# A gated cross-attention and feed-forward block on one core: the first chunk's order of work, and the softmax denominator's correction kept in PSUM

**Profile.** How to read it: one execution, slowest core, us unless ns; L and a number is a source line. 1 busy time by engine, 2 the same in 40 slices (tenths; PEclk the granted TensorE clock), 3 DMA queues, 4 the chain that set the end, 5 groups by cost and what they waited for, 6 DMA issues and landing times.

```text
span 199.4 us, 3387 instructions
## 1 busy us (share of the span) xinstructions
PE 176.8 (89%) x1239; PEld 132.1 (66%) x1239; DVE 134.3 (67%) x281; ACT 122.6 (62%) x219; POOL 82.3 (41%) x110
## 2 busy tenths in 40 slices
PE   6999887236989989999999999999999999898992
PEld 5567526134556876487687964876879649675991
DVE  2789997850265892877499938774999277935524
ACT  3361697007479988743569977535699771439721
POOL 3539887496002619135808160358081700710000
PEclk9999999955999999999999999999999999999997
DMA  6998000000006000000100000001000000000002
GB/s 170 267 330 244 0 2 5 0 0 2 0 0 213 1 0 3 26 26 0 54 2 2 0 3 26 30 0 53 2 3 0 0 30 26 28 27 0 3 0 105
DMA packets 10026, 8.38 MB, mean 42 GB/s; under 512 B 3181, under 2 KB 9738, under 8 KB 10010
## 3 DMA queue, kind: packets, MB, share of 16 engines
q1 hardware_dynamic: 9554, 8.03, 12.9%
q10 hardware_dynamic: 456, 0.14, 0.5%
HBM read 6.07 MB, written 2.10 MB: 41 GB/s over the span
## 4 chain that ended last, share of the span: by engine, by line
PE 55%; DVE 24%; ACT 9%; issue 4%; DMA 4%; POOL 2%; SPq 1%; DVEq 0%
PE ps L1103 13%; PE ps L1083 6%; PE ps L904 6%; PE ps L1087 6%; PE ps L1031 5%; PE ps L1057 4%; DMA wfc_sb<-in_L_ffn_W_fc 4%; DVE shifted L696 3%; PE ps L895 3%; DVE row_max L702 3%; PE ps L1094 2%; PE ps L1020 2%; PE ps L1040 2%; DVE den_fix L708 2%; DVE oT L714 2%
## 5 line engine op out<-in xcount | busy, mean ns | idle before, releaser
L320 POOL TENSOR_TENSOR shifted<-shifted,row_max 128x512 f32<-128x512 f32 x32 | 32.8, 1043 | 44.5 <-DVE row_max L702 44.5
L1103 PE MATMUL ps<-wprojT,h_hi 128*128 128x288 f32 x128 | 36.4, 309 | 0.0
L1103 PE MATMUL ps<-wprojT,h_lo 128*128 128x288 f32 x128 | 34.6, 295 | 0.0
L742 DVE TENSOR_TENSOR h_lo<-ps,h_hi 128x512 fp32r<-128x512 f32 x32 | 22.1, 691 | 9.2 <-ACT h_hi L518 9.2
L513 ACT ACTIVATE ps<-ps,bias_cols,wscale 128x512 f32<-128x512 f32 x32 | 23.8, 745 | 4.9 <-PE ps L1094 4.9
L1103 PEld LDWEIGHTS ps<-wprojT,h_hi 128*128 128x128 f32 x128 | 24.1, 188 | 0.4
L1103 PEld LDWEIGHTS ps<-wprojT,h_lo 128*128 128x128 f32 x128 | 24.1, 188 | 0.2
L434 ACT ACTIVATE probsT<-ps 128x512 f32<-128x512 f32 x32 | 18.3, 596 | 9.0 <-PE ps L1031 8.8
L1083 PE MATMUL ps<-x2T_hi,wfcT 128*128 128x512 f32 x64 | 21.0, 418 | 0.6 <-DVE h_lo L742 0.6
L696 DVE TENSOR_TENSOR shifted<-ps,mask_neg 128x512 f32<-128x512 f32 x32 | 20.6, 683 | 0.1
L1031 PE MATMUL ps<-ident,shifted 128*128 128x128 f32 x128 | 18.8, 278 | 1.8 <-ACT probsT L434 0.8
(11 more groups left out here) (142 smaller groups left out, 326.6 us busy)
## 6 DMA issues: line engine op xcount, KB each, us to landing
wfc_sb<-in_L_ffn_W_fc SPq DMA_DIRECT2D x2, 512.0 KB, 7.0
wproj_sb<-in_L_ffn_W_proj SPq DMA_DIRECT2D x1, 1024.0 KB, 8.6
wproj_sb<-in_x SPq DMA_DIRECT2D x2, 512.0 KB, 4.4
out<-x_front SPq DMA_DIRECT2D x8, 128.0 KB, 1.7
out<-wproj_sb SPq DMA_DIRECT2D x8, 128.0 KB, 1.7
x_front<-in_x SPq DMA_DIRECT2D x2, 256.0 KB, 3.6
x_front<-in_x SPq DMA_DIRECT2D x1, 512.0 KB, 6.8
wk_sb<-in_L_xattn_Wk SPq DMA_DIRECT2D x1, 256.0 KB, 5.7
```

Of the source, the lines that this page charges most:

```text
L320: nc.gpsimd.tensor_tensor(scores, scores, row_max[:, u].unsqueeze(2).broadcast_to([P, HH, KC]), ALU.subtract)\
L742: nc.vector.tensor_tensor(h_lo[:, f], bank(key), h_hi[:, f].bitcast(F32), ALU.subtract)\
L1103: last = nc.tensor.matmul(dst[:, 0:DOWN], h[:, f, t * P:(t + 1) * P], wprojT[:, f], start=(f == 0 and n == 0), stop=(f == FC - 1 and n == ...
```

**Starting point.**

| | before |
|---|---|
| time, median of 3 runs | 201.7 us (201.7 to 202.46) |
| time of the profiled execution | 201.1 us |
| span of the profiled execution | 199.4 us |
| TensorE matmul (PE) busy | 176.8 us, 89% |
| VectorE (DVE) busy | 134.3 us, 67% |
| ScalarE (ACT) busy | 122.6 us, 62% |
| GpSimd (POOL) busy | 82.3 us, 41% |

**Reference program.**

```python
def fake_quant_weight(w):                      # 8 bits, one scale per tensor
    scale = max(abs(w)) / 127
    return clip(round(w / scale), -128, 127) * scale

def qat_lora_linear(x, W, b, A, B):
    return x @ fake_quant_weight(W).T + b + 2.0 * ((x @ A.T) @ B.T)

def attention(query, ctx, mask):
    q, k, v = heads(query @ Wq + bq), heads(ctx @ Wk + bk), heads(ctx @ Wv + bv)
    weights = softmax(q @ k.T / sqrt(16) + mask * -1e9)
    return merge_heads(weights @ v) @ Wo + bo

x = x + tanh(g_xattn) * attention(layernorm(x), ctx, mask)
h = gelu(qat_lora_linear(layernorm(x), W_fc, b_fc, A_fc, B_fc))   # exact gelu
x = x + tanh(g_ffn) * qat_lora_linear(h, W_proj, b_proj, A_proj, B_proj)
```

**Patch.** In the first chunk: VectorE subtracts A's low parts (`low_a`, which frees bank 7) and computes W_proj's scale behind `normalise(0, 1)`, ahead of the second layernorm; `low_a` stood behind that layernorm. GpSimd rounds W_proj only when the second layernorm's output is complete. TensorE transposes the first half of W_fc ahead of the projection's first part and the second half behind its last part, and transposes B_fc behind the second layernorm's output. ScalarE's evictions (copies from PSUM) stand in a new order to match, one conversion of W_proj stands ahead of `t1`, and its two reads stand behind the first and the fourth gelu. In all chunks: the product of the denominator and its guessed inverse is written back to the denominator's PSUM bank, not to the SBUF tile `den_fix`, and the last step of `normalise` reads it there; that step's signal is the bank's release.

```diff
@@ -155,7 +155,7 @@
         shifted = sb("shifted", [P, UNITS, T, 2, KC])
         row_max = sb("row_max", [P, UNITS, HH])
         probsT = sb("probsT", [P, KD, PAIRS, N])
-        den_ln, den_guess, den_fix = sb("den_ln", [P, N]), sb("den_guess", [P, N]), sb("den_fix", [P, N])
+        den_ln, den_guess = sb("den_ln", [P, N]), sb("den_guess", [P, N])
         oT = sb("oT", [P, KD, N])
         x2T_hi, x2T_lo = sb("x2T_hi", [P, KD, N], F32R), sb("x2T_lo", [P, KD, N], F32R)
         t1, t2 = sb("t1", [LR, N], F32R), sb("t2", [LR, N], F32R)
@@ -202,7 +202,7 @@
             ("stats_ready", "moments_ready", "var_eps_ready", "rstd_ready", "normed_ready"))
         minus_mean_ready, mean_off_ready = sem("minus_mean_ready"), sem("mean_off_ready")
         max_ready, shifted_ready = sem("max_ready"), sem("shifted_ready")
-        den_ln_ready, den_guessed, oT_ready = sem("den_ln_ready"), sem("den_guessed"), sem("oT_ready")
+        den_ln_ready, den_guessed, den_fixed = sem("den_ln_ready"), sem("den_guessed"), sem("den_fixed")
         x_bo_ready, x2_b_ready = sem("x_bo_ready"), sem("x2_b_ready")
         x2hi_ready, t1hi_ready = sem("x2hi_ready"), sem("t1hi_ready")
         hidden_ready, h_hi_ready = sem("hidden_ready"), sem("h_hi_ready")
@@ -361,6 +361,7 @@
                 for pair in range(2):
                     inverse_deviation(1, slice(2 * pair, 2 * pair + 2), nth(c, 2, pair))
                 if c == 0:
+                    pool.wait_ge(normed_ready[1], T)
                     for half in range(2):
                         round_weights(1, half, wproj_halves[half], wproj_rounded, wproj_clipped)
                     bproj_split()
@@ -439,7 +440,7 @@
                 nc.scalar.activation(den_ln[:], bank(key), ACT.Ln).then_inc(den_ln_ready, 1)
                 act.wait_ge(den_ln_ready, nth(c, KD, m))
                 if m == 1:
-                    act.wait_ge(oT_ready, nth(c, KD, 0))
+                    wait_read(act, ("den", c, 0))
                 nc.scalar.activation(den_guess[:], den_ln[:], ACT.Exp, scale=-1.0).then_inc(den_guessed, 1)
 
             def copy_t2(c, t):
@@ -542,13 +543,11 @@
                 unround_wfc(0)
                 guess_inverse(0, 1)
                 unround_wfc(1)
+                read_wfcT(0)
+                normalise_input(1, range(T))
                 gate_row(bproj_gated, 1)
-                normalise_input(1, range(T))
                 normed_transposed(1)
-                read_wfcT(0)
                 read_wfcT(1)
-                read_bfcT(0)
-                read_bfcT(1)
                 queries_out(1, 0)
 
             def attention_start(c):
@@ -599,8 +598,13 @@
                     key = ("x2T", c, k)
                     wait_full(act, key)
                     nc.scalar.activation(x2T_hi[:, k], bank(key), ACT.Copy).then_inc(x2hi_ready, 1)
+                if c == 0:
+                    read_bfcT(0)
+                    read_bfcT(1)
                 if c < LAST:
                     queries_out(c + 1, 1)
+                if c == 0:
+                    unround_wproj(0)
                 key = ("lora1", c)
                 wait_full(act, key)
                 if c == 0:
@@ -608,14 +612,12 @@
                 nc.scalar.activation(t1[:], bank(key)[0:LR], ACT.Copy, scale=lora_gain[:, 0:1]).then_inc(t1hi_ready, 1)
                 if c == 0:
                     act.preload_act_table(ACT.Gelu)
-                    unround_wproj(0)
                     unround_wproj(1)
-                    read_wprojT(0)
                 for f in range(FC):
                     gelu(c, f)
                     hidden_high(c, f)
-                    if c == 0 and f == 1:
-                        read_wprojT(1)
+                    if c == 0 and f in (0, 3):
+                        read_wprojT(f // 3)
                 if c < LAST:
                     act.preload_act_table_set(EXP_AND_LN)
             copy_t2(LAST, 0)
@@ -705,14 +707,14 @@
             def normalise(c, m):
                 den, o = ("den", c, m), ("o", c, m)
                 dve.wait_ge(den_guessed, nth(c, KD, m))
-                nc.vector.tensor_tensor(den_fix[:], bank(den), den_guess[:], ALU.mult).then_inc(freed(den), 1)
+                nc.vector.tensor_tensor(bank(den), bank(den), den_guess[:], ALU.mult).then_inc(den_fixed, 1)
                 wait_full(dve, o)
                 nc.vector.scalar_tensor_tensor(oT[:, m], bank(o), -1.0, den_guess[:], ALU.mult, ALU.mult)\
                     .then_inc(freed(o), 1)
-                wait_read(dve, den)
+                dve.wait_ge(den_fixed, nth(c, KD, m))
                 wait_read(dve, o)
-                nc.vector.scalar_tensor_tensor(oT[:, m], den_fix[:], 2.0, oT[:, m],
-                                               ALU.subtract, ALU.mult).then_inc(oT_ready, 1)
+                nc.vector.scalar_tensor_tensor(oT[:, m], bank(den), 2.0, oT[:, m], ALU.subtract, ALU.mult)\
+                    .then_inc(freed(den), 1)
 
             def gated_attention(c, pair):
                 key = ("proj", c, pair)
@@ -791,8 +793,9 @@
                 dve.wait_ge(x_loaded[1], 16)
                 layernorm_stats(0, 1, range(T))
                 layernorm_moments(0, range(T), 3)
+                normalise(0, 1)
+                low_a()
                 weight_scale(1)
-                normalise(0, 1)
 
             def attention_start(c):
                 row_maxima(c, 4)
@@ -838,7 +841,6 @@
                 layernorm_apply(1, c, (0, 1), nth(c, 2, 0))
                 layernorm_apply(1, c, (2, 3), nth(c, 2, 1))
                 if c == 0:
-                    low_a()
                     nc.vector.tensor_scalar(ffn_gain[:], wscale[:, 1:2], gates_tanh[:, 1:2], None, ALU.mult)
                 if c:
                     gated_ffn(c - 1, 2)
@@ -1050,7 +1052,7 @@
                 done(last, key)
 
             def project(c, m, pair):
-                pe.wait_ge(oT_ready, nth(c, KD, m))
+                wait_read(pe, ("den", c, m))
                 key = ("proj", c, pair)
                 dst = claim(key) if m == 0 else bank(key)
                 for t in (2 * pair, 2 * pair + 1):
@@ -1075,8 +1077,6 @@
             def up_high(c, f):
                 if c == 0 and f in (0, FC // 2):
                     wait_read(pe, ("wfcT", f // (FC // 2)))
-                if c == 0 and f == 0:
-                    wait_read(pe, ("bfcT", 1))
                 dst = claim(("up", c, f))
                 for k in range(KD):
                     pe.wait_ge(x2hi_ready, nth(c, KD, k))
@@ -1090,6 +1090,8 @@
             def up_lora(c, f):
                 if f == 0:
                     wait_read(pe, ("lora1", c))
+                    if c == 0:
+                        wait_read(pe, ("bfcT", 1))
                 key = ("up", c, f)
                 done(nc.tensor.matmul(bank(key), bfcT[:, f * P:(f + 1) * P], t1[:], start=False, stop=True), key)
 
@@ -1154,11 +1156,11 @@
                     scores(c + 1, 0)
                 for f in range(EARLY):
                     up_low(c, f)
-                if c == 0:
-                    transpose_wproj(0)
                 if c < LAST:
                     for f in range(EARLY):
                         up_lora(c, f)
+                if c == 0:
+                    transpose_wproj(0)
                 for f in range(EARLY, FC):
                     up_high(c, f)
                     up_low(c, f)
@@ -1166,9 +1168,9 @@
                         for early in range(EARLY):
                             up_lora(c, early)
                     up_lora(c, f)
-                    if c == 0 and f == 2:
+                    if c == 0 and f == 3:
                         transpose_wproj(1)
-                    if c < LAST and f == 4:
+                    if c < LAST and f == (4 if c else 5):
                         scores(c + 1, 1)
 
             def attention_first():
@@ -1195,15 +1197,13 @@
                 spread_wmax(1)
                 weighted_values(0, 1)
                 pe.wait_ge(wo_loaded, 16)
+                transpose_wfc(0)
                 for pair in range(2):
                     project(0, 0, pair)
-                transpose_wfc(0)
-                transpose_wfc(1)
                 for pair in range(2):
                     project(0, 1, pair)
+                transpose_wfc(1)
                 transpose_normed("xT", 0, 1, range(T))
-                transpose_bfc(0)
-                transpose_bfc(1)
                 queries(1, 0)
 
             def attention_start(c):
@@ -1279,6 +1279,9 @@
                     attention_last(c)
                 transpose_normed("x2T", 1, c, range(2))
                 transpose_normed("x2T", 1, c, range(2, T))
+                if c == 0:
+                    transpose_bfc(0)
+                    transpose_bfc(1)
                 if c < LAST:
                     queries(c + 1, 1)
                 if c:
```

**Forecast.** It took the late release of PSUM bank 7, for which TensorE idles 6.77 us, as the bound. 11.3 + 1.7 - 0.9 - 0.9 = 11.2 us, taken as 10.8, gave 190.9 us, range 188.5 to 195.

**Outcome.** The kernel now needs 5.9% less time.

| | before | after |
|---|---|---|
| time, median | 201.7 us (200.44 to 202.46, 4 runs) | 189.73 us (188.97 to 190.34, 4 runs) |
| ratio, 95% interval | | 0.941 (0.9351 to 0.947) |
| span of the profiled execution | 199.4 us | 188.2 us |
| PE busy | 176.8 us, 89% | 174.0 us, 92% |
| DVE busy | 134.3 us | 132.2 us |

A forecast was written before the change was run, and what follows sets the result against it.

The forecast's parts named there:

- the release of bank 7 bounds the stretch, and the input transposes move to about 36 us: First chunk: TensorE idles 6.77 us until A's low parts free bank 7; with them early, input transposes follow the projection.
- the clock stays mostly high: TensorE, half clock in 40 to 50 us before: query product ends before 40 us, clock probably stays mostly high.
- GpSimd's rounding slows the last two normalisations, 2.34 us against 0.74: Second layernorm: rounding W_proj behind it takes GpSimd away from the last two normalisations, 2.34 us against 0.74 before them.
- the denominator in PSUM removes no operation, so it is given nothing: Denominator's correction: keeping it in PSUM removes no operation, so the forecast credits it with nothing.
- the projection and what follows come about 0.5 us sooner: First chunk: the projection and what follows it come about 0.5 us sooner.
- x2T_hi sooner: ScalarE, first chunk: x2T_hi at 40.9 us instead of 52.18 us, a gain of 11.3 us.
- less from x2T_hi to the first gelu: 8.5 us before; a W_proj conversion fills a wait, its read moves behind the gelu, bfcT reads move in: 1.7 us less.
- a read in the gelu loop: W_proj's read, moved behind the first gelu, comes back inside the gelu loop and costs 0.9 us.
- B_fc's transposes on TensorE's path: TensorE, nearly always busy from x2T_hi on, has B_fc's transposes on its path, costing 0.9 us.
- not all of the 11.2 us will pass through, so 10.8 us: Whole kernel: the terms sum to 11.2 us, cut to 10.8 us because not all will pass through.
- The forecast's other side, 203 us: Later rounding holds the conversion ahead of t1, half clock through up products, PSUM operands slow every chunk: about 203 us; slower 0.02.

**Why the prediction was close, and where its steps missed.**

**The main cause.** The kernel became 12 us faster (201.7 to 189.73 us) mostly because VectorE's subtraction of A's low parts, about 0.6 us of work, no longer stands behind the second layernorm. It is the last reader of PSUM bank 7, and the next owner of that bank is the second chunk's transposed input. While it stood late, TensorE was idle for 6.77 us, and all that its fixed order put behind the input transposes, the feed-forward transposes of the first chunk among it, started late too. Moving this one step in the kernel before gave 7.7 us of the 12.5 us that the first chunk gained (194.45 us); putting it back in the changed kernel lost 7.4 us (196.5 us). The two agree from both ends.

**The whole account of the first chunk.** It is counted from W_fc's scale to the table load behind the last gelu, which went from 46.85 to 34.36 us, 12.49 us less. Each part taken out of the changed kernel lengthened the stretch as follows:

| part taken out | longer by |
|---|---|
| A's low parts ahead of the layernorm | 7.41 us |
| new orders of TensorE and ScalarE | 1.82 us |
| GpSimd rounds W_proj behind the layernorm | 1.61 us |
| denominator's correction in PSUM | 0.82 us |
| sum | 11.66 us |

12.49 - 11.66 = 0.83 us are left. They hold the one part not run by itself, W_proj's scale behind the last correction of the denominator and not ahead of it, and whatever the parts do to one another: by the 7.70 us that the low parts gave in the kernel before, 0.54 us would be left. The scale's operations took 0.88 us before (30.95 to 31.83 us in VectorE's timeline), which fits; this last share is argued, not shown.

**Step: the release of bank 7 bounds the stretch, and the input transposes move to about 36 us.** Right: they moved to 35.39 us, and the query product ended at 39.06 us, where the forecast had it before 40. The release alone is worth 7.4 to 7.7 us of the 12.5.

**Step: the clock stays mostly high.** Right: the granted clock was 1.00 in 40 to 46 us, where it had been 0.52. The clock is a consequence, though. With TensorE kept busy by small matmuls in the wait and bank 7 released as late as before, the clock was 1.00 in that window and the kernel took 201.49 us against 202.38 us: about 1 us.

**Step: GpSimd's rounding slows the last two normalisations, 2.34 us against 0.74.** Right: 0.73 us in the changed kernel, 2.35 us with GpSimd no longer waiting for the layernorm, and 1.61 us on the path. The Trainium skill ("SBUF — State Buffer", section "SBUF: two separate sides") says that VectorE and GpSimd take a shared pair of ports by exclusive lock, VectorE when it runs in a 2-port mode, or when it reads two SBUF inputs beside a GpSimd operation that reads SBUF. The traces agree in effect: the pair of operations grows by 1.6 us beside a rounding, and is back at its usual length without it.

**Step: the denominator in PSUM removes no operation, so it is given nothing.** Wrong in its reasoning. It removes no operation, but it takes away an SBUF operand. The first correction of the first chunk read two SBUF tiles while GpSimd rounded W_fc, and took 1.49 us where the other seven had a median of 0.69. With the correction put back in SBUF it took 1.50 us again, and the first chunk was 0.82 us longer. This is what the same section of the Trainium skill says of two SBUF inputs, and the row of 1.49 us stood in the trace of the kernel before. Some of it was given back. In the first correction of each later chunk the product written to PSUM held VectorE's next operation back, 0.73 us from start to start and not 0.61, and each later chunk was about 0.15 us longer, 0.45 us for three. The net is near 0.4 us, and the times alone (ratios 0.941 and 0.9414) can't show it.

**Step: the projection and what follows come about 0.5 us sooner.** Mis-sized. The first update of x behind the projection started 10.27 us behind W_fc's scale before (35.30 - 25.03) and 8.72 us after (34.60 - 25.88): 1.55 us. The denominator accounts for 0.8 us of it. The rest, about 0.7 us, fits W_proj's scale (0.88 us of operations), which no longer stands ahead of the last correction; the forecast gave no source for its 0.5 us.

**Terms of the sum, against the measured ones.** The forecast added 11.3 us (x2T_hi sooner) and 1.7 us (less from x2T_hi to the first gelu), took off 0.9 us for a read in the gelu loop and 0.9 us for B_fc's transposes on TensorE's path, and had 11.2 us.

- x2T_hi came 12.77 us sooner, not 11.3 (27.15 to 14.38 us behind W_fc's scale). This term made nearly the whole miss. About 1 us of the 1.47 is the projection, just told; the rest is that x2T_hi started 0.42 us behind the last normalisation (39.84 to 40.26 us), where the forecast's figures leave about 0.85 us (40.9 us against 42.15 - 0.5 - 1.6 = 40.05 us).
- B_fc's transposes are on TensorE's path, as forecast: 0.86 us, not 0.9. They now stand ahead of the query product, and ScalarE's `t1` waits for what TensorE does behind that. In the kernels before and after:

```profile
52.09 1.88 PE L904 MATMUL ps<-xnT,wq_sb 128*128 128x512 f32 x4
55.88 0.69 ACT L608 ACTIVATE t<-ps,lora_gain 128x512 fp32r<-128x512 f32 x1 [1.18 <-PE ps L1071]
```

```profile
41.05 1.88 PE L906 MATMUL ps<-xnT,wq_sb 128*128 128x512 f32 x4
44.82 0.69 ACT L612 ACTIVATE t<-ps,lora_gain 128x512 fp32r<-128x512 f32 x1 [0.22 <-PE ps L1073]
```

From the query product to `t1` it is 3.79 us before and 3.77 us after. From x2T_hi to `t1` it is 3.70 us before (55.88 - 52.18) and 4.56 us after (44.82 - 40.26).

- From `t1` to the first gelu it is 4.81 us before and 2.96 us after. This is 1.85 us less, for the conversion and the read of W_proj that left this place, where the forecast had 1.7 us.
- The gelu loop gave back 1.27 us (11.19 to 12.46 us), not 0.9: the read that moved in, a wait of 0.24 us for TensorE, and a small rest.

Together 12.77 - 0.86 + 1.85 - 1.27 = 12.49 us.

**Step: not all of the 11.2 us will pass through, so 10.8 us.** The reason missed, and the size was luck. Behind the first chunk every kernel with the denominator in SBUF had 127.51 to 127.56 us left, however long its first chunk was, so the first chunk's gain passed through whole. What was given back is 0.44 us, in the four kernels with the denominator in PSUM (127.91 to 127.96 us). That brings the spans, start marks taken out, to 174.37 - 162.32 = 12.05 us, and the times to 11.97 us. The forecast of 190.9 us was 1.2 us above the measured 189.73.

**The forecast's other side, 203 us.** It had three conditions. The first, that GpSimd's later rounding holds the conversion of W_proj ahead of `t1`, and the second, that the clock stays at half, did not come: `t1` waited for TensorE and not for the conversion, and the granted clock was 1.00. The third, that PSUM operands slow the later chunks' corrections, came at a small price, the 0.44 us just told.

**What stays open.** Why a product written to PSUM holds back VectorE's next operation in some places and not in others. And how much the clock cost in all before: 1.1 us came back with the clock kept for part of the stretch, and by the rows at the lower clock it was at most 2.8 us, an estimate.

**What to carry to other kernels.**

Where PSUM banks have a fixed sequence of owners, a long idle stretch of TensorE is read by asking who is the last reader of the bank that it claims next; if that reader is a short operation that stands late in another engine's order, moving it is worth the wait and everything queued behind it. A change that removes no operation can still shorten one: look at the longest of a group against its median, and at what GpSimd did in that moment. And when parts of a change are weighed with few runs, count from a common event in the trace, since the start of the compared stretch alone moved by up to 2 us between these executions.

**What the runs showed of the hardware that was not expected.**

- The same idle stretch did not always bring the clock down. Two runs had 2.07 us of TensorE idle ahead of B_fc's transposes. With the low parts moved alone, the query product behind it took 2.88 us, at a granted clock of 0.66; with all but the orders of TensorE and ScalarE changed, it took 1.88 us, at 1.00. The first had a further wait of 1.33 us ahead of the last part of the projection, just before; the second had none.
- An operation of VectorE that writes PSUM can hold back the next one. With the product in PSUM the next operation started 0.73 us behind it in the first correction of each later chunk, with the product in SBUF 0.61 us, in four kernels of either form; in the first chunk there was no such difference.
- The start of W_fc's scale lay between 24.68 and 26.71 us in eight profiled executions whose work up to there is the same. In six of them it came 14.06 to 14.09 us behind VectorE's first maximum over W_fc, which starts when that weight has landed (10.59 to 12.65 us); in the other two another delay of 0.2 and 1.5 us came in between.
